# A graph-network kernel's node stage in 49 steps of 1024 nodes, with the scaled h kept in PSUM

**Trace summary.** The page is one execution under the profiler, slowest core; times in us unless marked ns, Lnnn a source line. Parts: engine busy times, 40 slices in busy tenths (PEclk is TensorE's granted clock), DMA queues, the critical chain, the costliest instruction groups (busy, mean ns, idle before and its releaser), DMA issues.

```text
span 929.2 us, 15402 instructions
## 1 busy us (share of the span) xinstructions
PE 740.7 (80%) x3602; PEld 515.6 (55%) x3602; DVE 724.0 (78%) x1254; ACT 709.2 (76%) x1570; POOL 588.8 (63%) x602
## 2 busy tenths in 40 slices
PE   1488878777787778877788733999999999999996
PEld 1355655445555556555555512666666666666664
DVE  5699878877788777887778761888888888888887
ACT  0588767776677766777667432999999999999997
POOL 7777777777777777777777305655555555555540
PEclk9999887888887888887788756999999999999998
DMA  6335344434344334543343232333433334444431
GB/s 107 49 83 127 93 92 104 116 92 94 93 116 104 92 92 94 118 102 92 92 96 94 62 90 59 111 114 110 111 110 111 110 110 112 108 114 107 114 92 50
DMA packets 157188, 91.43 MB, mean 98 GB/s; under 512 B 71338, under 2 KB 147748, under 8 KB 157156
## 3 DMA queue, kind: packets, MB, share of 16 engines
q1 hardware_dynamic: 131890, 64.54, 25.2%
q0 software_dynamic: 18880, 25.73, 14.0%
q10 hardware_dynamic: 6392, 0.90, 0.7%
HBM read 52.31 MB, written 38.79 MB: 98 GB/s over the span
## 4 chain that ended last, share of the span: by engine, by line
POOL 33%; ACT 23%; issue 19%; DVE 7%; PE 5%; DMA 2%; ACTq 0%; DVEq 0%; POOLq 0%; SPq 0%
POOL x_src L494 33%; ACT below L1091 7%; ACT e_msg L1073 6%; DVE row_out L846 3%; ACT z_sq L1078 3%; ACT o_t L1096 2%; PE psum L962 2%; ACT z_log L1101 2%; ACT e_exp L1084 1%; PE psum L917 1%; PE psum L919 1%; DMA seg_rows<-mrg,cut_at 1%; DVE state L735 1%; DMA x_src<-in_x_dram,src_idx 1%; PE psum L970 1%
## 5 line engine op out<-in xcount | busy, mean ns | idle before, releaser
L494 POOL DMA_INDIRECT x_src<-in_x_dram,src_idx x368 | 372.6, 1013 | 112.1 <-issue 110.6
L517 POOL DMA_INDIRECT log_d<-seg_rows,pair_row x196 | 186.5, 952 | 154.6 <-DVE o_sum L822 107.6
L1048 ACT ACTIVATE row_out<-psum,eps_col 128x1024 f32<-128x1024 f32 x49 | 54.6, 1114 | 139.0 <-PE psum L925 138.9
L917 PE MATMUL psum<-ident,attr 128*128 128x128 f32 x392 | 114.2, 388 | 40.0 <-DMA x_src<-in_x_dram,src_idx 39.7
L1057 ACT ACTIVATE off_p<-node_ids,minus_p 128x128 bf16<-128x128 bf16 x392 | 119.2, 389 | 26.1 <-DVE mid_int L612 26.0
L703 DVE TENSOR_TENSOR_SCAN state<-same_bc,state,psum 128x512 f32<-128x512 f32 x49 | 62.8, 1281 | 92.6 <-PE psum L919 92.4
L962 PE MATMUL psum<-below,mean_w 128*128 128x512 f32 x196 | 110.7, 647 | 10.9 <-ACT below L1091 4.7
L917 PEld LDWEIGHTS psum<-ident,attr 128*128 128x128 f32 x392 | 91.0, 286 | 49.6 <-issue 29.0
L813 DVE SCALAR_TENSOR_TENSOR e_msg<-psum,b_c,e_exp 128x512 f32<-128x512 f32 x98 | 73.6, 751 | 51.4 <-ACT e_exp L1086 51.0
L954 PE MATMUL psum<-w_t,e_msg 128*128 128x64 f32 x784 | 108.3, 281 | 1.7 <-ACT e_msg L1073 1.7
L919 PE MATMUL psum<-ident,x_src 128*128 128x128 f32 x392 | 108.6, 374 | 0.0
(11 more groups left out here) (173 smaller groups left out, 1465.0 us busy)
## 6 DMA issues: line engine op xcount, KB each, us to landing
seg_rows<-row_out SPq DMA_DIRECT2D x98, 256.0 KB, 2.7
x_src<-in_x_dram SPq DMA_DIRECT2D x97, 128.0 KB
out_dram<-row_out SPq DMA_DIRECT2D x97, 128.0 KB, 1.8
attr<-in_edge_attr_dram SPq DMA_DIRECT2D x91, 128.0 KB, 2.4
x_src<-in_x_dram,src_idx POOLq DMA_INDIRECT x368
log_d<-seg_rows,pair_row POOLq DMA_INDIRECT x196, 2.6
attr<-in_edge_attr_dram ACTq DMA_DIRECT2D x6, 128.0 KB, 6.2
x_src<-in_x_dram,src_slot POOLq DMA_INDIRECT x24
```

The costliest lines, as they stand in the source:

```text
L494: nc.gpsimd.indirect_dma_start(out=x_src[:, slot, k, half, :], out_offset=None, in_=x, in_offset=bass.IndirectOffsetOnAxis(ap=which, axis= ...
L517: nc.gpsimd.indirect_dma_start(out=agg[:, j % 4, 2 * q:2 * q + 2, :].rearrange("p k c -> p (k c)"), out_offset=None, in_=seg_rows[0:NO_ROW ...
L917: t.matmul(msg_ps[:, s.slot % 2, k * P:(k + 1) * P], attr[:, s.slot, k].rearrange("p h c -> p (h c)"), ident[:, :], start=True, stop=False)
```

**Old kernel.**

| what | value |
|---|---|
| median time of 3 runs | 933.88 us |
| time of the profiled execution | 930.95 us |
| its span | 929.2 us |
| span of the node stage's steady part, one step of 512 nodes | 3.51 us from one Ln to the next |
| busy, 700 to 800 us: TensorE, VectorE, ScalarE, GpSimd | 96.90, 83.35, 97.38, 53.70 us |
| granted TensorE clock, 0 to 520 us and 700 to 800 us | 0.85 and 1.00 of full speed |
| chain that ended last, 700 to 760 us: largest shares | issue 21.8%, Square 19.0%, relu 17.4% |

**Reference program.**

```python
msg = relu(x[src] + edge_attr) + EPS
m = segment_max(msg, dst)
e = exp(msg - m[dst])
alpha = e / segment_sum(e, dst)[dst]
agg = segment_sum(alpha * msg, dst)      # zero where a node has no edge
out = agg + x
h = out @ W1.T + b1                      # W1: 128 x 64
h = relu(layer_norm(h, g1, be1))         # over the 128 hidden channels
y = h @ W2.T + b2                        # W2: 64 x 128
return layernorm(x + y)                  # over the 64 channels
```

**Modification.** One step takes 1024 nodes, eight on each partition, so that there are 49 steps; the gathers per step go from two to four. Most instructions of the node stage are twice as wide and half as many. W1 is no longer padded with zeros to 128 rows: each of the two node halves takes a product over its own 64 partitions. VectorE writes the scaled h back into the PSUM banks where h lies, and ScalarE's relu reads it there and writes `h_n` in SBUF. `ot_ps` and `y_ps` have one bank each, and `var_ps` has two, with one copy of each; `h_ps` has two copies in four banks, where it had four copies. `y_ps` had two copies before. The order of the operations within each engine's turn is new, and the pipeline has fewer places. Buffers of the edge stage are taken over under new names. The core of the diff:

```diff
-    NB = -(-N // GROUP)
+    NB = -(-N // NODES)
+# NODES = 1024, K = 8, PAIRS = 4
-        ot_ps = psum[:, 0, 0:2 * P]
-        h_ps = psum[:, 1:5, :].rearrange("p s (r n) -> p s r n", r=2)
-        var_ps = psum[:, 5, :]
-        y_ps = psum[:, 6:8, 0:G * C]
+        ot_ps = psum[:, 0, :]
+        h_ps = psum[:, 1:5, :].rearrange("p (s h) n -> p s h n", h=2)
+        var_ps = psum[:, 5:7, :]
+        y_ps = psum[:, 7, :]
...
 # VectorE, new order of one turn
+                s = slot.step(-2)
+                    dve.wait_ge(hinv_made, s.j + 1)
+                    v.scalar_tensor_tensor(h_ps[:, s.slot % 2], h_ps[:, s.slot % 2], b1_c[:, 0:1], inv[:, s.slot % 2],
+                                           ALU.add, ALU.mult).then_inc(h_scaled, 1)
+                s = slot.step(-4)
+                    dve.wait_ge(z_squared, s.j + 1)
+                    v.tensor_reduce(z_var[:, s.slot % 2, :], z_sq[:, s.slot % 2], AX_X, ALU.add).then_inc(zvar_made, 1)
                 s = slot.step(-3)
                     dve.wait_ge(y_made, s.j + 1)
                     z, z_sum and centred z, each after the one before
+                s = slot.step(-4)
                     dve.wait_ge(zinv_made, s.j + 1)
                     res = z * z_inv
+                s = slot.step(1)
+                    dve.wait_ge(agg_here[s.slot], 16 * PAIRS * s.turn + 16 * PAIRS)
+                    v.tensor_tensor(o_sum[:, s.slot % 2], agg[:, s.slot % 4], x_in[:, s.slot], ALU.add).then_inc(o_summed, 1)
...
 # TensorE, new order of one turn
                 s = slot.step(0)
                     pe.wait_ge(o_summed, s.j + 1)
+                    for q in range(PAIRS):
                         ins = t.transpose(ot_ps[:, q * P:(q + 1) * P], ...)
+                s = slot.step(-3)
+                    wait(pe, z_made, s.j)
+                    t.matmul(y_ps, ones_b[:, :], b2_part...)
+                    pe.wait_ge(h_relu, s.j + 1)
+                    for k in range(K):
+                        ins = t.matmul(y_ps[:, k * C:(k + 1) * C], h_n[...], w2_t[:, :], ...)
+                s = slot.step(-1)
+                    pe.wait_ge(sq_made, s.j + 1)
+                    for half in range(2):
+                        ins = t.matmul(var_ps[:, half, :], mean_w[:, :], sq[:, s.slot % 2, half, :], start=True, stop=True)
+                s = slot.step(0)
+                    pe.wait_ge(o_copied, s.j + 1)
+                    wait(pe, h_relu, s.j - 1)
+                    for half in range(2):
+                        ins = t.matmul(h_ps[:, s.slot % 2, half, :], w1_t[half * C:half * C + C, :],
+                                       o_t[half * C:half * C + C, s.slot % 2, :], start=True, stop=True)
...
 # ScalarE, new order of one turn
+  step(-1): Square   sq <- h_ps
+  step(0):  Copy     o_t <- ot_ps
+  step(-4): Square   z_sq <- z
+  step(-2): Relu     h_n <- h_ps           (waits for h_scaled)
+  step(-4): Ln, Exp  z_log, z_inv
+  step(-1): Ln, Exp  inv <- var_ps, inv
```

More of the change, by code:

```diff
@@ L25 @@
 GROUP = P * G
+K = 8
+NODES = P * K
+PAIRS = K // 2
 EPS = 1e-07
@@ L99, in gnn_resnorm @@
     MASKS = 6
-    SUMS_MADE = 7
-    BLOCKS_FOUND = 11
-    PAIRS_FOUND = 12
+    SUMS_MADE = 8
+    BLOCKS_FOUND = 12
+    PAIRS_FOUND = 13
     MERGED = 10
@@ L107, in gnn_resnorm @@
     MID = HALF
-    tail_nodes = (N - (NB - 1) * GROUP) // G
-    assert (N - (NB - 1) * GROUP) % G == 0
+    tail_nodes = (N - (NB - 1) * NODES) // K
+    assert (N - (NB - 1) * NODES) % K == 0
     mask_dram = nc.dram_tensor("mask_dram", (MASKS, HALF), BF16, kind="Internal").ap()
@@ L159, in gnn_resnorm @@
         vecs = sb("vecs", [P, 3])
-        w1_t = sb("w1_t", [P, 2, P])
+        w1_t = sb("w1_t", [P, P])
         w2_t = sb("w2_t", [P, C])
         b1_c = sb("b1_c", [P, 1])
[L163 to L167, removed]
+        b2_row = sb("b2_row", [3, C])
+        b2_rest = sb("b2_rest", [3, 2, C])
+        b2_cut = sb("b2_cut", [3, 3, C], BF16)
+        b2_sum = sb("b2_sum", [3, 2, C])
+        b2_part = sb("b2_part", [3, C], BF16)
         ones_b = sb("ones_b", [3, P], BF16)
@@ L172, in gnn_resnorm @@
         src_slot = sb("src_slot", [P, EARLY, G, 2], I32)
-        x_src = sb("x_src", [P, RE, G, 2, C])
-        attr = sb("attr", [P, RE, G, 2, C])
+        rows_in = sb("rows_in", [P, 2, RE, G, 2, C])
+        x_src = rows_in[:, 0]
+        attr = rows_in[:, 1]
         same_bc = sb("same_bc", [P, RE, GROUP])
         state = sb("state", [P, 3, RE * GROUP + 1])
[L177 to L180, removed]
+        work = sb("work", [P, 4, 2, GROUP])
+        below = work[:, 0]
+        e_exp = work[:, 1]
+        e_msg = work[:, 2]
+        log_d = work[:, 3]
         quot = sb("quot", [P, RE * GROUP + 1])
@@ L193, in gnn_resnorm @@
         mrg = sb("mrg", [P, 17])
[L196 to L200, removed]
+        codes = sb("codes", [P, NB, PAIRS], I32)
+        code_part = sb("code_part", [P, 2, NB, PAIRS], I32)
+        odd_has = sb("odd_has", [P, NB, PAIRS])
+        some = sb("some", [P, NB, PAIRS])
+        upto = sb("upto", [P, NB, PAIRS])
         block_n = sb("block_n", [P, NB])
@@ L203, in gnn_resnorm @@
         block_0 = sb("block_0", [P, NB])
[L204 to L220, removed]
+        pair_row = sb("pair_row", [P, NB, PAIRS], I32)
+        agg = quot[:, 0:4 * K * C].rearrange("p (r k c) -> p r k c", r=4, k=K)
+        x_in = rows_in[:, :, :, :, :, :].rearrange("p a t k h c -> p (a t k h c)").rearrange("p (r k c) -> p r k c", r=R, k=K)
+        o_sum = state[:, 0, 0:2 * K * C].rearrange("p (r k c) -> p r k c", r=2, k=K)
+        o_t = state[:, 0, 2 * K * C:4 * K * C].rearrange("p (r n) -> p r n", r=2)
+        sq = state[:, 1, 0:2 * NODES].rearrange("p (r h n) -> p r h n", r=2, h=2)
+        inv = state[:, 2, 0:2 * NODES].rearrange("p (r h n) -> p r h n", r=2, h=2)
+        h_n = same_bc[:, :, :].rearrange("p t n -> p (t n)").rearrange("p (r h n) -> p r h n", r=2, h=2)
+        z = work[:, 0:2].rearrange("p a s n -> p (a s n)").rearrange("p (r k c) -> p r k c", r=4, k=K)
+        z_sq = work[:, 3].rearrange("p s n -> p (s n)").rearrange("p (r k c) -> p r k c", r=2, k=K)
+        z_sum = sb("z_sum", [P, 2, K])
+        z_var = sb("z_var", [P, 2, K])
+        z_log = sb("z_log", [P, 2, K])
+        z_inv = sb("z_inv", [P, 2, K])
+        res = row_out[:, :, :, :, :, :].rearrange("p s k h w c -> p (s k h w c)").rearrange("p (r k c) -> p r k c", r=4, k=K)
         pads_set = sem("pads_set")
@@ L444, in nodes @@
                     if s.known and s.j == NB - 1:
-                        sp.dma_start(x_in[0:tail_nodes, s.slot, :, :], x[s.j * GROUP:N, :].rearrange(
-                            "(p k) c -> p k c", k=G)).then_inc(x_here[s.slot], 16)
+                        sp.dma_start(x_in[0:tail_nodes, s.slot, :, :], x[s.j * NODES:N, :].rearrange(
+                            "(p k) c -> p k c", k=K)).then_inc(x_here[s.slot], 16)
                     else:
                         sp.dma_start(x_in[:, s.slot, :, :], node_rows(x, s.j)).then_inc(x_here[s.slot], 16)
-                s = slot.step(-10)
+                s = slot.step(-9)
                 if s:
@@ L456, in nodes @@
                         sp.dma_start(node_rows(out, s.j), res[:, s.slot % 4, :, :]).then_inc(out_stored[s.slot], 16)
-            pipeline(sp, nodes, NB, R, 0, 10)
+            pipeline(sp, nodes, NB, R, 0, 9)
             for i in range(R):
@@ L629, in _ @@
             dve.wait_ge(w_turned, 1)
-            then(v.memset(w1_t[:, :, :], 0.0))
             for half in range(2):
                 rows = slice(half * C, half * C + C)
-                then(v.tensor_copy(w1_t[rows, half, :], w_ps[rows, 0:P]), last=False)
+                then(v.tensor_copy(w1_t[rows, :], w_ps[rows, 0:P]), last=False)
             then(v.tensor_copy(w2_t[:, :], w_ps[:, P:P + C]), last=False)
             then(v.memset(ones_b[:, :], 1.0), last=False)
-            then(v.tensor_copy(b2_cut[:, 0], b2_row[:, :, :]))
-            then(v.tensor_tensor(b2_rest[:, 0], b2_row[:, :, :], b2_cut[:, 0], ALU.subtract))
+            then(v.tensor_copy(b2_cut[:, 0], b2_row[:, :]))
+            then(v.tensor_tensor(b2_rest[:, 0], b2_row[:, :], b2_cut[:, 0], ALU.subtract))
             then(v.tensor_copy(b2_cut[:, 1], b2_rest[:, 0]))
@@ L644, in _ @@
             then(v.scalar_tensor_tensor(b2_sum[:, 1], b2_cut[:, 1], ident[0:3, 1:2], b2_sum[:, 0], ALU.mult, ALU.add))
-            then(v.scalar_tensor_tensor(b2_part[:, :, :], b2_cut[:, 2], ident[0:3, 2:3], b2_sum[:, 1], ALU.mult, ALU.add))
+            then(v.scalar_tensor_tensor(b2_part[:, :], b2_cut[:, 2], ident[0:3, 2:3], b2_sum[:, 1], ALU.mult, ALU.add))
             v.tensor_copy(b1_c[:, :], w_ps[:, P + C:P + C + 1]).then_inc(w_made, 1)
@@ L665, in count_up_to @@
                 dve.wait_ge(p_dve, 6)
-                v.tensor_tensor(upto[:, :, 1], upto[:, :, 0], upto[:, :, 1], ALU.add).then_inc(p_dve, 1)
+                v.tensor_tensor(upto[:, :, 1::2], upto[:, :, 0::2], upto[:, :, 1::2], ALU.add).then_inc(p_dve, 1)
```

(120 more changed lines are left out.)

29 lines of the change are left out of this document (14 added, 15 removed).

**Predicted.** The prediction took a loop over two turns, 6.73 us per step, as the bound: 323 us instead of 340 saves 17, filling and draining cost some 8, so 9 to 10 less: 924 us (904 to 939, 8 times in 10).

**After the run.** The kernel now needs 0.73% more time.

The changed kernel takes 942.59 us (median of 20 runs, 931.14 to 955.26), against 932.38 us for the kernel before in 20 runs taken beside it (927.99 to 935.62). The ratio is 1.0073 with a 95% interval of 1.0046 to 1.0100: slower by about 0.7%. The ratio leaves out runs more than 1.5% above the fastest of their kernel (six of the changed kernel's 20), so it is smaller than the quotient of the two medians, 1.011.

A forecast was written before the change was run, and what follows sets the result against it.

The forecast's parts named there:

- The loop over two turns: Node stage: TensorE's transposes wait for VectorE's o_sum, its reduction for z_sq; 13.45 us per two turns, 6.73 per step.
- 48 of 6.73 are 323: Node stage: 48 step intervals of 6.73 us take 323 us, against 340 for 97 of 3.51; 17 us less.
- Filling and draining 8 us longer: Both ends of the node stage: the wider first and last steps fill and drain some 8 us longer.
- Neither engine alone allows much less than 6.3 us: Node stage, per 1024-node step: ScalarE's eight operations need some 6.3 us, TensorE's work 6.2 to 6.6 us.
- That the loop hides what the shorter W1 products save: Node stage, TensorE: the 6.73 us loop sets the step, so W1's shorter products bring no gain.
- The strongest way to a slower end: Node stage: single PSUM copies and in-order waits make turns 7.1 us, kernel 942 us; any slower end had chance 0.18.

**Why the forecast of a faster kernel was wrong.**

The forecast was 924 us (904 to 939), and the kernel took 942.59. The main cause of the measured outcome is a wait for one small VectorE addition: o_sum, the sum of the gathered rows and x, stood last in VectorE's turn, and TensorE's transposes, which open its next turn, wait for it. At the full clock TensorE stands idle there for 0.60 to 0.97 us per step of 6.5 us. With these waits the clock that it is granted doesn't hold for the whole stage: it was 1.00 from 676 to 729 us, then fell and rose in turn up to 860 us, and was 0.88 on the mean between 640 and 840 us, down to 0.53 in a stretch, where the kernel before, with TensorE busy for 194.07 of those 200 us, had 1.00. With o_sum alone moved forward in VectorE's turn, TensorE had no idle time, the clock was 1.00, and the kernel took 877.32 us, 5.7% less than the kernel before. With products that nobody uses added in the idle time the kernel took 920.57 us, and with W1 padded to 128 rows as before 914.87 us, both at a clock of 1.00. So three edits that take away all or most of the idle time, each in another way, bring the clock back. Why it falls at one moment and not at another, with the same waits, is not shown. The Trainium skill, on the page "TensorE: Matmul & The Clock Gate" (Part 1: The HAM clock gate), says: "the default state is throttled, and activity releases the throttle." The traces agree: in the kernel before and in the three runs in which TensorE hardly waited, the clock of these 200 us was 1.00 (2.4 GHz), and in the changed kernel, with its waits, 0.88.

Point by point:

- **The loop over two turns: right.** The forecast summed the products, Ln and Exp, the wait for z_sq and six VectorE operations to 13.45 us per two turns. At the full clock two steps took 6.33 and 6.70 us, 13.03 together, and in the trace TensorE and VectorE waited at the two places named, for o_sum and for z_sq. The parts fit too: 6.92 us from the transposes to the end of Exp (forecast 7.3), 2.13 to the next reduction (2.25) and 3.99 to the transposes after it (3.9).
- **"48 of 6.73 are 323": this is the step that failed.** It took the loop at the full clock for the whole stage. The forecast had found the waits, but priced them as lost time only, and put the loss of clock at nothing. The 48 intervals took 342.2 us, 7.13 each, so of the 17 us that they were to save only 1.2 came; at 6.51 us they would have been 312.7. So the clock cost 29.5 us in the profiled execution, more than the whole gain that was forecast. The two runs that kept the loop and filled the idle time show the same, at a clock of 1.00: 6.55 us per step with the added products and 6.44 with the padded W1, over all 48 intervals.
- **Filling and draining 8 us longer: too small.** In the two profiles the first Ln came 5.6 us later, and the time from the last Ln to the end grew by 9.4 us, 15.0 us together. The first Ln is later because the first o_sum waits for four gathers instead of two (2.5 us), and because 4.0 us more pass from there to the Ln; the first gather itself was 0.9 us earlier. At the end 4.7 us belong to the last store: it now has 106 partitions instead of 84, and from its issue to the end of the span passed 6.9 us instead of 2.2. Cut into 96 and 10 partitions, in a single execution, it was 2.8 us from the first of the two issues.
- **"Neither engine alone allows much less than 6.3 us": too high.** Without the wait a step took 5.67 us, with TensorE busy all the time and ScalarE for 197.77 of 200 us. On TensorE, from start to start, the transposes and bias took 0.91 us, y 1.83, the mean 1.87 and W1 1.06. The forecast's loop has 0.95, 2.1 and 1.95 for the first three, which leaves 1.2 to 1.6 for W1 in its 6.2 to 6.6 us. On ScalarE the durations of the step's eight operations add up to 6.2 us, near the estimated 6.3, but they overlap and fitted into 5.67.
- **That the loop hides what the shorter W1 products save: right, and not far enough.** The saving of 0.75 us became idle time of TensorE, and that idle time cost clock. In this order of the work the products with 64 rows make the kernel some 22 us slower than those padded to 128, by the ratios to the kernel before (1.0073 against 0.9838), and 28 us by the medians.
- **The strongest way to a slower end, 7.1 us per turn and 942 us: the size came true, the reason didn't.** It blamed the single copies of the PSUM results and the waits in order, so the close number is luck. The same single copies allow 5.67 us per step once o_sum comes earlier; what made 6.5 into 7.1 was the clock.

Set against the kernel at 877.32 us, with o_sum moved forward, the time that the changed kernel loses falls into two parts: from 7.13 to 6.51 us per step is the clock, 30 us over 48 steps, and from 6.51 to 5.65 us is the loop itself, 41 us. Both come from the place of o_sum. What the scaled h in PSUM does by itself was not tested (the relu of 1024 columns took 1.20 us there, against 0.80 us for 512 columns before).

**What to carry to other kernels.**

When a change shortens TensorE's work, look at what TensorE will wait for next: an idle time in each turn can cost clock on top of its own length, here 30 us of clock on top of 41 us of a longer loop. In a software pipeline, let an operation that only needs data from memory go where its engine waits anyway, and not last in a turn when the engine that reads it needs it at the start of its own. To find out whether the clock or the wait is at fault, add work that nobody uses in the idle time: if the granted clock rises and the kernel gets faster, it is the clock.

**What the runs showed of the hardware that was not expected.**

- The clock fell, to 0.58 from 731 to 733 us, after turns in which TensorE was idle for less than a microsecond at a time, twice in 13 us (0.60 and 0.88 to 0.97 us from 703 to 729 us). The later falls up to 860 us came after waits of up to 1.65 us, such as the one that ends at 743.72. While the clock was low, the products filled the whole turn (6.80 of 6.80 us busy from 744.6 us), and it came back. The padded W1 products left waits of up to 0.4 us in some turns, and there it stayed at 1.00.
- The times of the changed kernel spread over 24 us in 20 runs, and those of the kernel before over 8; of the changed kernel's runs the fastest had a mean clock of 0.855 over the whole span, the slowest 0.834. Each of the three kernels that held the clock at 1.00 from 640 to 840 us stayed within 4 us, though in 4 runs only.
- Two fp32 products of 64 rows and 512 columns, on different halves of the partitions, took 1.06 us together, from their start to the next product, and the same two padded to 128 rows 1.82 (763.69 to 765.51 us in the run that padded them). The Trainium skill has this on the page "TensorE: Matmul & The Clock Gate" (Part 3: Packing small matmuls): products in different rows of the array run concurrently. The trace agrees in direction: 1.7 times as fast for the pair.
- While the last store, of 106 partitions, was alone on its way, from 938 to 942 us, the DMA share was 0.13. The Trainium skill, page "DMA: Bandwidth & Descriptors" (Why a DMA increments its semaphore by 16 and not by 1), gives the rule: the number of engines is the largest that is at most 16 and divides the slowest dimension of both sides, which for 106 is 2. The trace agrees, 2 of 16 being 0.125.
